# A second cross-attention by half batches in row and column halves, and expert results scattered by token and rank

## The diff under test

In the attention a block has two units of four heads. Heads of the lower and the upper 64 rows of the array alternate in `sc`, and their scores go to two banks. The queries are negated, so that the row minimum is the exponential's bias and ScalarE reads the bank itself, with the row sum accumulated. VectorE divides before the transposes. `pv` puts out head by query, in alternating column halves, and `ot` is gone. `tr` is one unit behind `sc`.

In the last sublayer the barrier between anchors and experts is gone. The routing also yields for each slot of a tile its token and rank. GpSimd scatters each result tile by an indirect DMA (`sc`) to the row of its token (anchors) or of token and rank (experts); padding slots have an index out of bounds. SyncE loads the 16 blocks, six rows per token side by side, into the place of the expert weights; TensorE adds four of the six through diagonal matrices of the weights, VectorE the other two.

```diff
 elif u == "sc":                                     # TensorE
-    b, n = use(("s2", g), g % 2)
...
+    for j in range(2):
+        m = 2 * r + j
+        for c in range(2):
+            for hh in range(2):
+                rows = slice(64 * hh, 64 * hh + 64)
...
+                h = mm(t, banks[bs[hh]][:, j * 256 + c * 128:...], q[rows, ...], k, True, True)
 elif u == "pv":
...
-            h = mm(t, o_, f_p[g % 3][:, ...128 keys x 128 queries], f_v[nb % 3][:, ...65], sc == 0, sc == 1)
+    for m in range(4):
+        for c in range(2):
+            for hh in range(2):
+                h = mm(t, banks[b][64 * hh:64 * hh + 64, m * 128:(m + 1) * 128], f_v[g % 3][:, ...64], f_p[m // 2][:, at:at + 128], c == 0, c == 1)
-elif u == "ot":
...
 elif u == "sc":                                     # ScalarE
-    a.activation(f_s[g % 5], f_s[g % 5], ACT.Exp)
+    for hh in range(2):
+        for j in range(2):
+            h = a.activation(f_s[g % 2][...256], banks[b][...256], ACT.Exp, scale=-1.0, bias=m[...], accum_out=m[...])
 elif u == "sc":                                     # VectorE
-    v.tensor_reduce(..., ALU.max)
-    v.tensor_tensor(f_s..., s3, m..., ALU.subtract)
+    for hh in range(2):
+        v.tensor_reduce(f_m[g % 4][...], banks[b]..., AX.X, ALU.min)
+elif u == "dv":
+    v.reciprocal(m[:, 8:12], m[:, 4:8])
+    for hh in range(2):
+        v.tensor_tensor(s3, s3, m..., ALU.mult)      # s3: half of f_s, 128 x 512
...
 # the last sublayer, GpSimd
 for u, n in steps_g():                               # anchors, then experts
     if u == "ga":
...
         p.indirect_dma_start(x2_ring[n % NX], None, xd1, IndirectOffsetOnAxis(ap=gidx...))
+    elif u == "sc":
+        b, k = U["dn", n]
+        p.wait_ge(bank_free[b], k + 1)
+        p.indirect_dma_start(to, IndirectOffsetOnAxis(ap=sidx...), y2_ring[n % NY], None, bounds_check=last, oob_is_err=False)
-for u, c in steps_i():
-    if u == "take":
-        for kk in range(6):
...
-            p.indirect_dma_start(y6[i % 12], None, ys1, IndirectOffsetOnAxis(ap=pos1[:, i:i + 1], axis=0))
 # SyncE
-    s.dma_start(to[i * 128:(i + 1) * 128, :], y2_ring[n % 4])
+for j in range(NY):
+    s.wait_ge(y2_out[j], ...)                        # all tiles scattered
+s.wait_ge(w_copied, NT1)
+for c in range(16):
+    s.dma_start(WB[:, c * 1536:(c + 1) * 1536], ys1[c * 768:(c + 1) * 768, :].rearrange("(p k) f -> p (k f)", k=6))
 # TensorE, for each block
+for kk in range(4):
+    mm(t, banks[b][:, 0:256], diag[c % 2][:, kk * 128:...], WB[:, c * 1536 + kk * 256:...], kk == 0, kk == 3)
 # VectorE, for each block
-for kk in range(6): v.scalar_tensor_tensor(xx, y6[i % 12], sbc(tw6, i), xx, ALU.mult, ALU.add)
+for kk in (4, 5): v.scalar_tensor_tensor(xx, WB[:, c * 1536 + kk * 256:...], sbc(tw6, 6 * c + kk), xx, ALU.mult, ALU.add)
+v.tensor_tensor(xx, banks[b][:, 0:256], xx, ALU.add)
```

More of the change, by code:

```diff
@@ L19 @@
 NTA = 31
+FAR = 1 << 20
 ROW0 = 2048 + 2048 + 8
@@ L867, in tensor_route @@
             yield
-            rb, n = use(("rows", no), at())
+            parted = KK == 6
+            rb, n = use(("rows", no), 0 if parted else at())
             t.wait_ge(bank_free[rb], n)
+            if parted:
+                rb2, n = use(("rows2", no), 1)
+                t.wait_ge(bank_free[rb2], n)
             for c in range(17):
@@ L874, in tensor_route @@
                     t.wait_ge(ro_scaled, 16 * no + c)
+                    if c == 1 and parted:
+                        t.wait_ge(ro_clear, 2)
                     for kk in range(KK):
-                        h = mm(t, banks[rb][:, 0:NT], view(lo, kk, [[KK, 128]]), view(hi, kk, [[KK, NT]]), c == 1 and kk == 0, c == 16 and kk == KK - 1)
+                        if parted:
+                            h = mm(t, banks[kk // 3][:, kk % 3 * NT:kk % 3 * NT + NT], view(lo, kk, [[KK, 128]]), view(hi, kk, [[KK, NT]]), False, c == 16)
+                        else:
+                            h = mm(t, banks[rb][:, 0:NT], view(lo, kk, [[KK, 128]]), view(hi, kk, [[KK, NT]]), c == 1 and kk == 0, c == 16 and kk == KK - 1)
+                        if c == 16 and parted and kk == 2:
+                            h.then_inc(bank_full[rb], 1)
                     if c < 16:
@@ L953, in vector_route @@
             v.wait_ge(vstep.sem, vstep.n)
+            if KK == 6:
+                v.wait_ge(bank_free[b], n + 1)
+                for i in range(2):
+                    v.memset(banks[i][:, 0:3 * NT], 0.0).then_inc(ro_clear, 1)
             yield
@@ L1450, in steps_f @@
                 yield u, 0
[L1451 to L1456, removed]
-                    yield "sc", i
[L1458 to L1461, removed]
-                if nb + 1 < 16:
[L1463 to L1470, removed]
+            before = {0: ("xnorm",), 1: ("xnormed", "pl0"), 2: ("pl1", "cnorm"), 3: ("cnormed", "pc0"), 4: ("pc1", "qk0"), 5: ("qk1",), 6: ("qk2",), 7: ("qk3",)}
@@ new lines, in steps_f @@
+            after = {3: ("lt0", "lt1"), 4: ("lg", "z1"), 5: ("z2", "z3"), 6: ("z4", "z5"), 7: ("z6", "z7")}
+            for i in range(36):
+                nb, odd = divmod(i, 2)
+                g, s = divmod(i, 8)
+                if i < 32:
+                    yield "sc", i
+                if odd and 0 <= nb - 1 < 16:
+                    yield "ow", nb - 1
+                    yield "norm", nb - 1
+                elif nb + 1 < 16 and not odd:
+                    yield "kx", nb + 1
+                if 0 <= i - 1 < 32:
+                    yield "tr", i - 1
+                if nb + 1 < 16:
+                    if odd:
+                        yield "kt", nb + 1
+                    yield ("kv1" if odd else "kv0"), nb + 1
@@ L1471, in steps_f @@
                 if g + 1 < 4:
-                    for u in before.get(s, ()):
+                    for u in before[s]:
                         yield u, g + 1
[L1474 to L1477, removed]
+                if i < 32:
+                    yield "dv", i
+                if not odd and 0 <= nb - 1 < 16:
+                    yield "pv", nb - 1
+                if odd and 0 <= nb - 1 < 16:
+                    yield "normed", nb - 1
@@ L1478, in steps_f @@
+                if 1 <= g < 4:
+                    for u in after.get(s, ()):
+                        yield u, g - 1
             for u in ("lt0", "lt1", "lg", "z1", "z2", "z3", "z4", "z5", "z6", "z7"):
@@ new lines, in tensor_second @@
+                    bs = []
+                    for hh in range(2):
+                        b, n = use(("s2", g, hh), 2 * r + hh)
+                        t.wait_ge(bank_free[b], n)
+                        bs.append(b)
+                    q, kl, kx = f_q[gg % 2], f_kl[gg % 2], f_kx[nb % 2]
+                    for j in range(2):
+                        m = 2 * r + j
+                        for c in range(2):
+                            for hh in range(2):
+                                rows = slice(64 * hh, 64 * hh + 64)
+                                k = kl[rows, m * 512 + bb * 128:m * 512 + bb * 128 + 128] if c else kx[rows, m * 128:m * 128 + 128]
+                                h = mm(t, banks[bs[hh]][:, j * 256 + c * 128:j * 256 + c * 128 + 128], q[rows, m * 512 + bb * 128:m * 512 + bb * 128 + 128], k, True, True)
+                                if j == 1 and c == 1:
+                                    h.then_inc(bank_full[bs[hh]], 1)
+                elif u == "tr":
+                    t.wait_ge(divided, 2 * g + 2)
+                    for hh in range(2):
+                        b, n = use(("t2", g, hh), 4 + hh)
+                        t.wait_ge(bank_free[b], n)
+                        for j in range(4):
+                            h = t.transpose(banks[b][:, j * 128:(j + 1) * 128], f_s[g % 2][:, hh * 512 + j * 128:hh * 512 + (j + 1) * 128], ident)
+                        h.then_inc(bank_full[b], 1)
+                elif u == "pv":
+                    for r in range(2):
+                        for hh in range(2):
+                            b, n = U["t2", 2 * g + r, hh]
+                            t.wait_ge(bank_free[b], n + 1)
+                    for what in ("kv0", "kv1"):
+                        b, n = U[what, g]
@@ new lines, in scalar_second @@
+                    for hh in range(2):
+                        b, n = U["s2", g, hh]
+                        a.wait_ge(least, 2 * g + hh + 1)
+                        for j in range(2):
+                            h = a.activation(f_s[g % 2][:, hh * 512 + j * 256:hh * 512 + j * 256 + 256], banks[b][:, j * 256:j * 256 + 256], ACT.Exp, scale=-1.0, bias=m[:, 2 * hh + j:2 * hh + j + 1], accum_out=m[:, 4 + 2 * hh + j:5 + 2 * hh + j])
+                        h.then_inc(bank_free[b], 1)
+                elif u == "tr":
+                    for hh in range(2):
+                        b, n = U["t2", g, hh]
@@ new lines, in vector_second @@
+                    for hh in range(2):
+                        b, n = U["s2", g, hh]
+                        v.wait_ge(bank_full[b], n + 1)
```

(201 more changed lines are left out.)

341 lines of the change are left out of this document (77 added, 264 removed).

## What the kernel has to compute

```python
def _L1_xattn_ref(x, latents, ...):          # 8 heads of 64, per batch block
    q = (ln @ Wq).reshape(b, m, h, d)        # m = 128 queries
    k = concat([rope(k_x), k_l]); v = concat([v_x, v_l])   # 128 + 128 keys
    attn = softmax(q * d**-0.5 @ k.T)        # 128 x 256 for each head
    return (attn @ v).reshape(b, m, 512) @ Wo

def _L1_ffn_ref(x, ...):                     # 2048 tokens
    # 6 of 32 experts for each token, weights tw; 1 of 16 anchors for each token
    routed = sum_k tw[t, k] * (silu(x @ w_gate[e]) * (x @ w_up[e])) @ w_down[e]
    shared = silu(x @ sg) * (x @ su) @ wsd
    anchor = (silu(x @ ag[l]) * (x @ au[l])) @ ad[l]
    return routed + shared + 0.1 * anchor
x = layernorm(x + _L1_xattn_ref(ctx, x, ...))
x = layernorm(x + _L1_ffn_ref(x, ...))
```

## The kernel as it stood

| what | value |
|---|---|
| median of 3 runs | 1937.52 us (1934.59 to 1940.49) |
| the profiled execution's own time | 1935.49 us |
| its span in the trace | 1933.7 us |
| TensorE matmul busy | 1525.9 us (79%) |
| VectorE busy | 936.9 us (48%) |
| ScalarE busy | 509.7 us (26%) |
| GpSimd busy | 486.5 us (25%) |
| chain that ended last | PE 57%, DVE 13%, issue 7% |

### Profiler output for the unedited kernel

One profiled execution on the slowest core, in us unless ns is written; L12 is line 12 of the kernel. 1 busy time (PEld: TensorE's weight loads), 2 busy tenths in 40 slices (PEclk: granted clock), 3 DMA queues, 4 the chain that ended last, 5 costly groups with the idle time before them and its releaser, 6 DMA issues.

```text
span 1933.7 us, 27920 instructions
## 1 busy us (share of the span) xinstructions
PE 1525.9 (79%) x10065; PEld 1168.7 (60%) x10065; DVE 936.9 (48%) x2370; ACT 509.7 (26%) x1209; POOL 486.5 (25%) x491
## 2 busy tenths in 40 slices
PE   7678985699999964599969999999759989998000
PEld 3456674599999952366646666667526568877000
DVE  7255556221221238988135456565584334444444
ACT  4214532122222210012113232323213245554000
POOL 2020000211111023323301010101022166663775
PEclk9989986799999976799979999999869999999555
DMA  6940000798989911000000000000066445556332
GB/s 194 260 158 13 13 13 23 309 341 328 331 321 331 326 45 40 22 1 1 1 22 12 1 23 1 12 1 12 12 225 226 148 136 160 159 156 129 112 103 87
DMA packets 111702, 232.29 MB, mean 120 GB/s; under 512 B 11552, under 2 KB 85040, under 8 KB 105296
## 3 DMA queue, kind: packets, MB, share of 16 engines
q1 hardware_dynamic: 94816, 184.75, 27.4%
q0 software_dynamic: 16752, 45.77, 9.3%
HBM read 197.04 MB, written 33.42 MB: 119 GB/s over the span
## 4 chain that ended last, share of the span: by engine, by line
PE 57%; DVE 13%; issue 7%; POOL 2%; DMA 2%; ACT 1%; POOLq 0%; another core or an unknown queue 0%; DVEq 0%; ACTq 0%; SPq 0%
PE bank L139 52%; DVE arena L2129 2%; PE bank L1914 2%; PE bank L1563 2%; DVE arena L164 1%; DVE arena L184 1%; DMA ys<-arena 1%; DVE arena L1359 1%; POOL arena L2154 1%; POOL arena L1267 1%; DVE arena L1725 1%; DMA arena<-xd,arena 1%; PE bank L1049 1%; DVE arena L167 0%; DMA arena<-ys,arena 0%
## 5 line engine op out<-in xcount | busy, mean ns | idle before, releaser
L139 PE MATMUL bank<-arena 128*128 128x128 f32 (+10 forms) x8676 | 1370.2, 334 | 153.0 <-issue 28.7
L139 PEld LDWEIGHTS bank<-arena 128*128 128x128 f32 (+5 forms) x8676 | 1025.6, 182 | 462.9 <-issue 313.8
L1989 POOL DMA_INDIRECT arena<-xd,arena x158 | 158.7, 1004 | 197.0 <-PE bank L1914 118.9
L1082 DVE TENSOR_SCALAR arena<-bank,arena 128x128 f32<-128x128 f32 x188 | 52.9, 344 | 272.0 <-PE bank L139 272.0
L177 POOL TENSOR_TENSOR arena<-arena 128x1 f32<-128x1 f32 (+1 forms) x64 | 52.8, 825 | 448.9 <-DVE arena L169 448.5
L1101 POOL DMA_INDIRECT arena<-xd,arena x47 | 45.2, 961 | 293.7 <-PE bank L1049 259.9
L1975 DVE COPY arena<-arena 128x768 f32 x127 | 72.4, 570 | 68.1 <-issue 40.8
L2154 POOL DMA_INDIRECT arena<-ys,arena x96 | 91.9, 957 | 45.8 <-issue 19.3
L1683 POOL TENSOR_TENSOR arena<-arena 128x512 f32<-128x512 f32 x16 | 20.3, 1267 | 305.0 <-DVE arena L1718 305.0
L184 DVE TENSOR_SCALAR arena<-arena 128x256 f32<-128x256 f32 x160 | 60.0, 426 | 62.1 <-issue 42.6
L1649 ACT ACTIVATE arena<-arena 128x512 f32<-128x512 f32 x64 | 40.3, 630 | 186.3 <-DVE arena L1737 186.3
(11 more groups left out here) (207 smaller groups left out, 1330.2 us busy)
## 6 DMA issues: line engine op xcount, KB each, us to landing
arena<-in_bank SPq DMA_DIRECT2D x47, 2052.0 KB, 8.7
ys<-arena SPq DMA_DIRECT2D x174, 128.0 KB, 3.3
arena<-kd SPq DMA_DIRECT2D x16, 1024.0 KB, 10.1
arena<-in_bank SPq DMA_DIRECT2D x8, 1536.0 KB
arena<-in_banka SPq DMA_DIRECT2D x31, 256.0 KB
arena<-in_ctx SPq DMA_DIRECT2D x8, 512.0 KB, 4.0
xd<-arena SPq DMA_DIRECT2D x8, 512.0 KB, 2.9
ysa<-arena SPq DMA_DIRECT2D x31, 128.0 KB
```

Source lines behind the costliest of these rows:

```text
L139: return t.matmul(o, l, r, start=start, stop=stop, skip_group_check=True)
L1082: h = v.tensor_scalar(h_ring[i % 3][:, (4 + m) * 128:(5 + m) * 128], banks[b][:, m * 128:(m + 1) * 128], sbc(w_ring[i % 5], 4100 + m), 0.0 ...
L1989: p.indirect_dma_start(x2_ring[n % 6], None, xd1, bass.IndirectOffsetOnAxis(ap=idx[:, i:i + 1], axis=0)).then_inc(x2_land[n % 6], 16)
```

## Expected

It took TensorE to bound the second attention, GpSimd's indirect DMAs the changed expert tiles, and indirect gathers the old last stretch. Sum: 1937 - 60 + 59 - 10 - 81 = 1845 us, range 1795 to 1895 us.

## Measured

The edit cost 0.97% of the run time.

The kernel takes 1955.5 us (median of 10 runs, 1952.07 to 1961.9) where the kernel before takes 1937.86 us: a ratio of 1.0097 with a 95% interval of 1.0079 to 1.0114, slower by about 1%. The profiled execution has a span of 1962.2 us; its time, 1965.01 us, lies above those of the ten.

A forecast was written before the change was run, and what follows sets the result against it.

The forecast's parts named there:

- The attention: Second attention, bound by TensorE: alternating array halves save 70 us on scores and value products; gain 60 us after waits.
- 10 us given back as waits: Second attention: transposes follow one unit behind instead of two, so some 10 us of the saving return as waits.
- The end: Last stretch, 146 us paced by 96 indirect gathers: direct loads and matmuls bring it to an estimated 65 us, 81 less.
- Two a tile are 2.32 us, above TensorE's pace, so GpSimd becomes the limit: Expert tiles: at 1.16 us per indirect DMA, 127 tiles take 295 us instead of 236, 59 us more.
- the barrier that is gone: Between anchors and experts: without the barrier some 10 us of drain and fill go.
- The other side: Expert tiles: scatter holds GpSimd twice a gather's time, tiles take 445 us, kernel near 1995 us; chance of slower 0.04.

## Review

### Why the prediction was wrong

**The main cause.** GpSimd had to issue two indirect DMAs for each of 127 tiles instead of one. Issued back to back they do not only fill GpSimd, they hold up TensorE's results, so the tiles went from 236 to 377 us. With the results stored by plain DMAs from SyncE, and everything else of the change in place, the tiles took 211 us and the kernel 1786 us; with the tiles loaded by plain DMAs and only the scatters on GpSimd, 1798 us. The second indirect DMA a tile thus costs some 157 to 169 us of the 1955.5, a little more than the rest of the change brings (156 us in the run with plain stores). (Neither run puts the right rows into the sums, so they price the DMA and are no kernels to use.)

**The attention was right.** Forecast: 70 us from alternating array halves, 10 us given back as waits, 60 us gained. The scores fell from 73.9 to 37.5 us (37 us less were forecast), the value products from 66.3 to 38.1 (33 less were forecast, 28 came). Over the stage TensorE was busy 68 us less and idle 12 us more, as the forecast had it, and the attention part alone makes the kernel 58 us faster (1883.87 against 1942.25). The Trainium skill, page "TensorEngine Tiling (Array Packing)", section "Theoretical Speedup", gives up to 2x for a dimension of 64; the scores reach it here (1.97). The kernel before had 64-row products too, but one half after the other and into one bank, at 0.144 us a record; alternating and into two banks, 0.073 us.

**The end was right.** 96 indirect gathers replaced by 16 loads and TensorE sums: 81 us forecast, 80 measured (147.0 to 66.9).

**The step that failed: "Two a tile are 2.32 us, above TensorE's pace, so GpSimd becomes the limit".** It had two errors. The smaller: the price of one indirect DMA was averaged over a stretch whose pauses were partly booked as other waits; back to back it is 1.0 us and 0.30 us to the next, 2.61 us for a pair, 37 us more over 127 tiles. The larger: it took GpSimd's issue and TensorE's work for independent, so that the slower of two paces would hold. The tiles took 2.99 us, slower than GpSimd's own 2.61 and far slower than TensorE's 1.68. At 2.61 us they would have taken 331 us; the other 46 us are about the time that GpSimd itself waited for ScalarE (38 us ahead of scatters, 6 ahead of gathers), which waited for TensorE's late results. 59 us more were forecast for the tiles and 10 us less for the barrier that is gone; the sublayer up to the last stretch grew by 156 us. The 10 us did not come: outside the tiles this part, with its longer routing, is 12 us longer, and 3 us longer with plain stores.

That this is interference was shown by a run in which GpSimd issued the same two DMAs a tile into spare buffers, awaited by nobody: TensorE got 139 matmul records done in 260 us, and 1489 in 220 us once GpSimd had stopped. Two gathers alone or two scatters alone did the same (216 and 171 records in 260 us). It was not tight buffers: three more result buffers and a later scatter changed nothing (377 against 379 us for the tiles, and GpSimd waited for ScalarE as long). Why the changed kernel suffers less than these runs is not shown. In it GpSimd must wait for ScalarE, and so for TensorE, and it may be that results come through in these pauses; but of the 213 signals that came over 0.5 us late, 59 fell into pauses of over 0.4 us, which make up 17% of the time.

The granted clock in the changed tiles, 0.85 instead of 0.99, may be part of the price, but cannot be the cause: at 0.52, about the lower of the two levels (1.2 GHz), products would take twice as long, where TensorE got a tenth as many records done in the same time (139 in 260 us against 181 in 33 us, both in the part of the anchor tiles). Nor were the DMA engines overloaded: their busy share in the tiles was 0.27, where it was 0.58 before the change and 0.63 with plain stores.

**The other side.** The forecast did name GpSimd's price in the tiles as the strongest way to a slower kernel, at 1995 us, but for a scatter that holds GpSimd twice as long as a gather. It holds it as long (1.03 against 1.01 us), and the chance of 0.04 for slower left out that the rest of the machine might not keep its pace.

**What stays open.** By which path GpSimd's back-to-back issue reaches TensorE was not settled. The Trainium skill, page "SBUF — State Buffer", section "SBUF: two separate sides", says that TensorE's port never waits for anyone; the runs with the DMAs beside the tiles show that TensorE's results do wait for something, and do not show for what. Since the ends of matmuls are modelled, it is open whether the products run late or only their signals; at the end of the run with both DMAs beside the tiles it was the signals, which came for 14 records within 0.22 us, 25 us after GpSimd's last packet. How much pause between two indirect DMAs is enough was not tried; with one a tile, every 1.7 us, the tiles took 1.68 and 1.75 us, against 1.58 us with GpSimd at rest.

### What to carry to other kernels

Count indirect DMAs per unit of TensorE work, not only GpSimd's busy share: here one per 1.7 us cost little and two nearly without a pause cost more than everything else gained. Keep one direction on a plain DMA queue where it can be, and when a step makes an idle engine issue twice as often, ask what its traffic does to the engines beside it before taking the slower of two paces. Half-height products gained their factor of two here once the halves alternated and wrote to two banks; which of the two it takes was not tried.

### What the runs showed of the hardware

- Indirect DMAs of 128 rows of 1 KB issued back to back (0.98 us for a gather, 1.01 for a scatter, 0.30 us between) cut TensorE to 139 to 216 matmul records in 260 us, where it does about 1,500 in 211 to 220 us otherwise. The stalled pace was 12 records in 33.6 us with gathers, with scatters and with both, and it lasted some 25 us beyond GpSimd's last packet in the run with both. ScalarE's and VectorE's instructions kept their lengths there.
- The TensorE records do not show it: with both indirect DMAs beside the tiles, ten TensorE records stand in the timeline within 3 us, while ScalarE, idle all the while, gets its next result 21 us after the one before. The start of the consumer, with a releaser called "remote", tells the true end.
- A scatter of 128 rows costs GpSimd as much as a gather. The DMA engines' own records have its last completion packet a median 2.1 us after the issue, a gather's 2.5 us in the kernel after, so neither landing was slow.
